# The last stage's product of ratios and row sums: groups of four batches, one contraction of 96 rows

## The chip, the cores and the metric

One Trainium2 chip, one of its cores. The metric is the device time of one execution in microseconds (us), as the median of three runs. The instruction engines are named as the profile names them: PE (matmul), PEld (its weight loads), DVE, ACT, POOL, and SP, which here only issues DMAs.

## The reference, cut to what matters

Queries x (32 batches of 100 rows, 512 wide) attend to a context (32 batches of 722 rows) in 8 heads of 128. There is no softmax between query and key: the mixed similarity is a weighted sum of a cosine term and a product of ratios, so the sum over the keys can be taken first.

```
q_ratio = 2 min(q_var, 1) / (q_var + 1)          # one number per head and query row; k_ratio likewise
var_component = einsum('hqn,hqm->hqnm', q_ratio, k_ratio)
mixed = cw * cosine_sim + vw * cov_component + ww * var_component
out = einsum('hqnm,hqmd->hqnd', mixed, f_v) @ w_out.T + b_out
x = x + out;  x = x + layernorm(x) @ W[idx] + b[idx]
```

The part of `out` that comes from `var_component` has rank one for each head and batch: the query's ratio times a row `sum over keys of k_ratio * f_v`, which after `w_out` is one row of 512 for each (batch, head). There are 32 x 8 = 256 such rows, called rank rows here. For a query row of batch b, the eight rank rows of batch b count, each weighted by the row's ratio of that head.

## The kernel before, in words

Every product with 16-bit operands is done three times: each operand is split into a high and a low half, and high x high, high x low and low x high are added in PSUM (`split_product`, lines 202 to 206).

The program has a first stage (weights, queries), a long stage over 192 key tiles, a short passage in which the small network that gives cw, vw, ww is worked out on a few rows, and the last stage, which begins at about 1541 us and is what the change touches. It runs over 25 output tiles of 128 query rows (`out_step` on each engine, i = 0 to 24, k = i mod 2 chooses between two buffers). The order on each engine is the order of the code; engines meet by semaphores only.

PE for tile i: the eight heads' products with the scaled output weights (24 matmuls of 128x512, L204 to L206 with `wh`), among them after head 1 the transposes of the ratios of tile i+1 (`out_turn_ratios`, L832) and after head 4 the four transposes of the normalised rows of tile i-1 (`out_turn`, L196); then the product of ratios and rank rows into the same PSUM bank (L204 to L206, `bank<-scratch`), which ends the bank and raises `b_o`; then the second layer's product for tile i-1 (`out_routed`, 12 matmuls, `fh` and `fl`), which waits for `b_lo`.

The ratios' product before: POOL (`out_ratios`, L596) multiplies the tile's eight ratios by a mask `batch_of` that says to which batch a row belongs, over 16 batches: 128x128 numbers `zf`. PE turns them (L832), ACT makes the high half `zh` (`out_ratios_high`, L1128), DVE the low half `zl` (`out_ratios_low`, L1452). The 256 rank rows lie in two groups of 128 (16 batches x 8 heads), as halves `rh` and `rl`. A tile meets one group, tile 12 both (`groups_of`), so there are 26 x 3 = 78 matmuls.

Beside this, DVE makes the low half of the next tile's left operand (`out_u_low`, L1417; ACT makes the high half, `out_u_high`, L1103), then `out_rest` for tile i-1 (L1440, raises `b_lo`), `out_finish` for tile i-2, then `out_residual` (L1424) and the moments of tile i; ACT normalises tile i (L1112). POOL adds the bias to the residual rows (`out_bias`, L588) after its `out_ratios` of the next tile. SP loads the residual rows of tile i (`out_step`, L512) once tile i-2's bias has been added.

Before tile 0, ACT makes eight high halves of the output weights (L1261) and then the two of the rank rows (L1265), and DVE the low halves in the same order (L1706, L1710); PE's heads of tile 0 wait for these one by one (`x_wol`), its ratios' product for both low halves of the rank rows (`x_rl`). The rank rows themselves come from PE's products on `smask` (`rank_product`, L924), which raise `x_rb` group by group.

Of the kernel before, what the change touches and what calls it, by code (L numbers as in the profile page):

```python
# [27 lines left out]
P = 128  # L28
# [7 lines left out]
def build(nc, x, ctx_1024, ln_g, ln_b, w_in, wp_w1, wp_b1, wp_ln_g, wp_ln_b, wp_w2, wp_b2,  # L36
# [21 lines left out]
    G1 = SPLIT // P * P  # L58
    MID = SPLIT // P
    assert QT * P == NR and NG == 2 and NR - G1 == QG and QT % 2 == 1 and MID % 2 == 0 and KT % 2 == 0  # L60

# [3 lines left out]
    with ExitStack() as ctx:  # L65
# [3 lines left out]
        def sem(name):  # L69
            return ctx.enter_context(nc.semaphore(name))  # L70
# [42 lines left out]
        def col(c, n=P):  # L113
            return cf[0:n, c:c + 1]
# [26 lines left out]
        def wait(eng, s, v):  # L141

            if v <= 0:
                return
            eng.wait_ge(s, v)
# [222 lines left out]
        tiled = cv.f32(P)  # L368
        batch_of = cv.f32((QT + 1) * BH).rearrange("p (i b) -> p i b", b=BH)
        assert cv.at <= at_fsb  # L370
# [36 lines left out]
        bo = cv.f32(DIM)  # L407
        zf = cv.f32(NG * P).rearrange("p (g b k) -> p g b k", g=NG, k=H)
        zh = cv.f16(2 * NG * P).rearrange("p (s g n) -> p s g n", s=2, g=NG)
        zl = cv.f16(2 * NG * P).rearrange("p (s g n) -> p s g n", s=2, g=NG)  # L410
        ld_bo = sem("ld_bo")
# [17 lines left out]
        with nc.Block() as block:  # L429
            @block.sync  # L430
            def _(sp):
# [84 lines left out]
            def _(pool):  # L516
# [73 lines left out]
                def out_ratios(i, groups):  # L590

                    wait(pool, z_t, i)
                    for g in groups:
                        mask = batch_of[:, i + g, :]
                        ratios = qr[:, i, :]
                        last = nc.gpsimd.tensor_tensor(zf[:, g], mask.unsqueeze(2).to_broadcast([P, BH, H]),  # L596
                                                       ratios.unsqueeze(1).to_broadcast([P, BH, H]), ALU.mult)
                    last.then_inc(z_f, 1)
# [92 lines left out]
                link(pool.memset(batch_of, 1.0))  # L691
                for e0, e1, shift in ((0, MID + 1, 0), (MID + 1, QT + 1, -P - SPLIT)):
                    part = batch_of[:, e0:e1, :]
                    link(pool.affine_select(out=part, in_=part, compare_op=ALU.is_ge, fill=0.0, base=P * e0 + shift,
                                            pattern=[[P, e1 - e0], [-NQ, BH]], channel_multiplier=1))
                    link(pool.affine_select(out=part, in_=part, compare_op=ALU.is_ge, fill=0.0, base=NQ - 1 - P * e0 - shift,
                                            pattern=[[-P, e1 - e0], [NQ, BH]], channel_multiplier=-1))
                out_ratios(0, (0,))
                pool.wait_ge(o_max, 1)
# [13 lines left out]
            def _(pe):  # L713
# [114 lines left out]
                def out_turn_ratios(i, k, groups):  # L828
                    pe.wait_ge(z_f, i + 1)
                    wait(pe, z_l, i)  # L830
                    for g in groups:
                        last = nc.tensor.transpose(ZT[:, (2 * k + g) * P:(2 * k + g) * P + P], zf[:, g].rearrange("p b k -> p (b k)"), ident[:, :])  # L832
                    last.then_inc(z_t, 1)
# [123 lines left out]
                key_apply(NB - 1, 1)  # L957
                out_turn_ratios(0, 0, (0,))
                pe.wait_ge(net_dve, DIAG_READY)
# [5 lines left out]
                def out_step(i, k, groups):  # L965
# [13 lines left out]
                    for g in groups:  # L979
                        last = split_product(OO[k], P, zh[:, k, g, :], zl[:, k, g, :], rh[:, g, :], rl[:, g, :], False, g == groups[-1])  # L980
                    last.then_inc(b_o, 1)
# [7 lines left out]
            def _(act):  # L989
# [134 lines left out]
                def out_ratios_high(i, k, groups):  # L1124
                    act.wait_ge(z_t, i + 1)
                    wait(act, b_o, i - 1)
                    g, n = groups[0], len(groups)
                    nc.scalar.activation(zh[:, k, g:g + n, :], ZT[:, (2 * k + g) * P:(2 * k + g + n) * P].rearrange("p (g n) -> p g n", g=n),  # L1128
                                         ACT.Copy).then_inc(z_h, 1)
# [125 lines left out]
                out_u_high(0, 0)  # L1255
                out_ratios_high(0, 0, (0,))

                act.wait_ge(net_to_act, AW_READY)
                act.wait_ge(net_pe, GLOBAL_READY)
                for h in range(H):  # L1260
                    nc.scalar.activation(wo(wh, h), woT[:, h, :], ACT.Copy, scale=aw[:, 0, h:h + 1]).then_inc(x_woh, 1)  # L1261
                for g in range(NG):
                    act.wait_ge(x_rb, g + 1)
                    act.wait_ge(net_to_act, WROW_READY)
                    nc.scalar.activation(rh[:, g, :], RB[g][:, :], ACT.Copy, scale=wrow).then_inc(x_rh, 1)  # L1265

                def out_step(i, k, groups):
# [18 lines left out]
            def _(dve):  # L1286
# [162 lines left out]
                def out_ratios_low(i, k, groups):  # L1449
                    dve.wait_ge(z_h, i + 1)  # L1450
                    g, n = groups[0], len(groups)
                    nc.vector.tensor_tensor(zl[:, k, g:g + n, :], ZT[:, (2 * k + g) * P:(2 * k + g + n) * P].rearrange("p (g n) -> p g n", g=n),  # L1452
                                            zh[:, k, g:g + n, :], ALU.subtract).then_inc(z_l, 1)

# [243 lines left out]
                out_u_low(0, 0)  # L1698
                out_ratios_low(0, 0, (0,))
# [3 lines left out]
                v.tensor_scalar(wrow, wrow, col(US), None, ALU.mult).then_inc(net_to_act, 1)  # L1703
                for h in range(H):
# [3 lines left out]
                for g in range(NG):  # L1708
                    dve.wait_ge(x_rh, g + 1)
                    v.scalar_tensor_tensor(out=rl[:, g, :], in0=RB[g][:, :], scalar=wrow, in1=rh[:, g, :],  # L1710
                                           op0=ALU.mult, op1=ALU.subtract).then_inc(x_rl, 1)

# [42 lines left out]
```

## Time and profile before

| what | us |
|---|---|
| median of three runs (lowest to highest) | 1776.61 (1773.41 to 1776.88) |
| profiled execution, its own time | 1775.47 |
| span, first to last instruction | 1773.8 |
| PE busy over the span | 1707.4 (96%) |
| DVE, POOL, ACT busy | 1411.8, 1287.3, 1123.7 |
| fp16 matmul of 128x512 (L204), mean length | 0.381 |
| fp16 matmul of 128x132 (L784, key stage), mean length | 0.220 |

The length of a matmul is longer than the distance from its start to the next start, since matmuls are pipelined: what one costs is read from the starts. In brackets behind an instruction stands the idle time of its engine before it and what ended that. A line with xN is a run of N instructions and its length that of the whole run.

### The profile page before, as it was taken

How to read it: one execution, taken by the hardware profiler on the slowest of the kernel's cores; microseconds unless marked ns; L12 is line 12 of the kernel's file. 1: busy time of each engine (PE TensorE's matmuls, PEld its weight loads, DVE VectorE, ACT ScalarE, POOL GpSimd, SP SyncE). 2: the span in 40 equal slices, each digit the busy share in tenths (PEclk: the TensorE clock that was granted, in tenths of full speed). 3: DMA queues.
4: the chain of work that ended last, by engine and by line, in shares of the span. 5: the costliest groups of instructions: out<-in, count | busy, mean ns of one | idle time of the engine just before them, and what ended most of it. 6: DMA issues, size and time to landing. Idle time of an engine off the chain costs nothing.

```text
span 1773.8 us, 38719 instructions
## 1 busy us (share of the span) xinstructions
PE 1707.4 (96%) x10980; PEld 972.9 (55%) x10980; DVE 1411.8 (80%) x5609; ACT 1123.7 (63%) x3324; POOL 1287.3 (73%) x3288
## 2 busy tenths in 40 slices
PE   2789999999999999999999999999999999899998
PEld 1455555555555555555555555555555555444444
DVE  6567778788888888888888888888888888666665
ACT  4566666677776777766777767766777666433332
POOL 4465558898888888888888888888888888312111
PEclk9999999999999999999999999999999999899999
DMA  6223323333333333333333333333333332011111
GB/s 171 59 60 78 89 48 76 69 80 79 79 78 77 76 78 81 77 77 79 78 76 77 79 79 77 80 75 78 75 81 78 76 78 66 13 54 60 60 60 42
DMA packets 267712, 131.00 MB, mean 74 GB/s; under 512 B 231954, under 2 KB 232109, under 8 KB 267500
## 3 DMA queue, kind: packets, MB, share of 16 engines
q1 hardware_dynamic: 263752, 121.72, 30.2%
q10 hardware_dynamic: 3748, 6.82, 1.0%
q8 instruction: 89, 1.46, 0.3%
q14 instruction: 123, 1.01, 0.2%
HBM read 67.12 MB, written 6.55 MB: 42 GB/s over the span
## 4 chain that ended last, share of the span: by engine, by line
PE 85%; DVE 5%; POOL 4%; issue 4%; ACT 1%; DMA 1%; SPq 0%; ACTq 0%; POOLq 0%; DVEq 0%
PE bank L204 23%; PE bank L205 23%; PE bank L206 23%; PE bank L784 5%; PE bank L786 5%; PE bank L811 3%; PE bank L800 1%; PE bank L728 1%; DVE scratch L1385 1%; PE bank L196 1%; POOL scratch L573 1%; DVE hb L218 1%; PE bank L924 1%; DMA scratch<-in_ctx_dram 0%; PE bank L741 0%
## 5 line engine op out<-in xcount | busy, mean ns | idle before, releaser
L204 PE MATMUL bank<-wh,scratch 128*128 128x512 f16 (+1 forms) x1936 | 736.7, 381 | 15.2 <-DMA scratch<-scratch 11.8
L205 PE MATMUL bank<-wl,scratch 128*128 128x512 f16 (+1 forms) x1936 | 736.3, 380 | 0.0
L206 PE MATMUL bank<-wh,scratch 128*128 128x512 f16 (+1 forms) x1936 | 736.1, 380 | 0.0
L1081 ACT ACTIVATE scratch<-bank,rc 128x128 f16<-128x128 f32 (+1 forms) x1536 | 417.2, 381 | 51.8 <-DVE rc L1377 51.8
L1385 DVE SCALAR_TENSOR_TENSOR scratch<-bank,rc,scratch 128x128 f16<-128x128 f32 (+1 forms) x1536 | 412.4, 341 | 44.1 <-ACT scratch L1081 44.0
L573 POOL TENSOR_TENSOR scratch<-scratch,cf 128x512 f16<-128x512 f16 (+1 forms) x384 | 394.4, 1048 | 16.3 <-ACT scratch L1081 13.4
L218 DVE BATCH_NORM_STATS2 hb<-bank 128x6 f32<-128x128 f32 (+1 forms) x1736 | 363.3, 276 | 35.9 <-PE bank L206 34.8
L206 PEld LDWEIGHTS bank<-wh,scratch 128*128 128x128 f16 (+1 forms) x1936 | 195.1, 101 | 225.2 <-issue 3.3
L204 PEld LDWEIGHTS bank<-wh,scratch 128*128 128x128 f16 (+1 forms) x1936 | 195.7, 101 | 196.7 <-DMA scratch<-scratch 15.9
L205 PEld LDWEIGHTS bank<-wl,scratch 128*128 128x128 f16 (+1 forms) x1936 | 195.1, 101 | 178.7 <-issue 3.5
L544 POOL TENSOR_TENSOR scratch<-xh,scratch 128x512 f16<-128x512 f32 x192 | 221.8, 1155 | 0.0
L784 PE MATMUL bank<-scratch 128*128 128x132 f16 (+1 forms) x1536 | 197.1, 220 | 3.2 <-POOL scratch L565 3.2
L786 PE MATMUL bank<-scratch 128*128 128x130 f16 (+1 forms) x1536 | 196.9, 220 | 0.0
L784 PEld LDWEIGHTS bank<-scratch 128*128 128x128 f16 (+1 forms) x1536 | 149.9, 98 | 27.3 <-issue 6.3
L1047 ACT ACTIVATE xh<-scratch,aff 128x511 f32<-128x511 f32 x192 | 163.3, 850 | 0.5 <-DVE aff L1356 0.5
L1061 ACT ACTIVATE hb<-hb 128x16 f32<-128x16 f32 x192 | 43.0, 224 | 190.1 <-DVE hb L218 190.1
L786 PEld LDWEIGHTS bank<-scratch 128*128 128x128 f16 (+1 forms) x1536 | 149.2, 97 | 22.4 <-issue 0.7
L1343 DVE BATCH_NORM_STATS2 bst<-scratch 128x6 f32<-128x512 f32 x192 | 128.0, 667 | 10.6 <-DMA scratch<-in_ctx_dram 10.5
L596 POOL TENSOR_TENSOR scratch<-scratch,qr 128x128 f32<-128x128 f32 x26 | 10.8, 416 | 172.8 <-PE bank L832 172.7
L1056 ACT ACTIVATE scratch<-xh 128x512 f16<-128x512 f32 x192 | 120.9, 630 | 6.1
L1097 ACT ACTIVATE qu<-bank 128x400 f32<-128x400 f32 x64 | 32.3, 504 | 108.1 <-PE bank L811 108.1
L1372 DVE TENSOR_REDUCE ss<-hb 128x8 f32<-128x32 f32 x192 | 35.4, 185 | 69.8 <-ACT hb L1061 69.8
(253 smaller groups left out, 2364.1 us busy)
## 6 DMA issues: line engine op xcount, KB each, us to landing
scratch<-in_ctx_dram SPq DMA_DIRECT2D x160, 256.0 KB, 2.9
scratch<-in_x_dram SPq DMA_DIRECT2D x50, 256.0 KB, 2.6
scratch<-scratch SPq DMA_TRANSPOSE x434, 2.5
out_dram<-scratch ACTq DMA_DIRECT2D x25, 256.0 KB, 2.0
scratch<-in_ctx_dram SPq DMA_DIRECT2D x32, 164.0 KB
qu<-in_L_xattn_w_in_dram SPq DMA_DIRECT2D x4, 512.0 KB, 7.4
qu<-in_L_xattn_w_out_dram SPq DMA_DIRECT2D x1, 2048.0 KB, 11.1
qu<-in_L_ffn_W_dram SPq DMA_DIRECT2D x1, 768.0 KB
```

The costliest lines, as they stand in the source:

```text
L204: nc.tensor.matmul(bank[0:n, :], hi, w_hi, start=start, stop=False, skip_group_check=True)
L205: nc.tensor.matmul(bank[0:n, :], hi, w_lo, start=False, stop=False, skip_group_check=True)
L206: return nc.tensor.matmul(bank[0:n, :], lo, w_hi, start=False, stop=stop, skip_group_check=True)
L218: last = nc.vector.bn_stats(hb[0:n, par, half * HH + k, :], bank[0:n, k * D:k * D + D])
L544: nc.gpsimd.tensor_tensor(xhl[0:n, k, :], xh[0:n, k, :], xhh[0:n, k, :], ALU.subtract).then_inc(k_lo, 1)
L573: nc.gpsimd.tensor_tensor(kq[0:n, k, hs, :], kh[0:n, k, hs, 2:RC], col(HALF, n).unsqueeze(2).to_broadcast([n, HH, D]), ALU.mult).then_inc( ...
L784: nc.tensor.matmul(bank[:, at + 2:at + MC], kq[0:n, k, h, :], kh[0:n, k, h, 2:MC], start=(t % KT == 0 and h % MB == 0), stop=False, skip_g ...
L786: last = nc.tensor.matmul(bank[:, at:at + RC], kl[0:n, k, h, :], kh[0:n, k, h, 0:RC], start=False, stop=end, skip_group_check=True)
L1047: nc.scalar.activation(xh[0:n, k, 0:DIM - 1], cin[0:n, t % KT, 0:DIM - 1], ACT.Identity, bias=aff[0:n, k, 1:2], scale=aff[0:n, k, 0:1]).th ...
L1081: last = nc.scalar.activation(kh[0:n, k, h, 2:RC], bank[0:n, n_h * D:n_h * D + D], ACT.Copy, scale=rc[0:n, k, h:h + 1])
L1343: nc.vector.bn_stats(bst[0:n, k, :], cin[0:n, t % KT, :]).then_inc(k_bn, 1)
L1385: last = nc.vector.scalar_tensor_tensor(out=kl[0:n, k, h, :], in0=bank[0:n, n_h * D:n_h * D + D], scalar=rc[0:n, k, h:h + 1], in1=kh[0:n, ...
```

## The change

The 32 batches are taken in eight groups of four (4 batches x 8 heads = 32 rows). A tile of 128 rows meets one group, and seven tiles (3, 6, ... 21) meet two, so there are 32 pairs of tile and group. The mask product `zf` now has the 32 columns three times over (96), so that after the transpose the same ratios stand on rows 0 to 31, 32 to 63 and 64 to 95. ACT writes the high half of all 96 rows into `zs`; DVE replaces rows 32 to 63 by the low half. The rank rows are stacked to match, in `rs`: high, high, low. One matmul with a contraction of 96 rows then does what three did.

`rs` is filled by 24 DMAs from `rh` and `rl` (12 for each of the two old groups), which SP issues ahead of the load for tile 2. `rs` lies where `smask` lay, so the first of them waits until both `rank_product` groups are done. ACT and DVE make the halves of rank group 0 after the fourth head's weights and not after the eighth.

```
+                def stack_rank_rows(g):
+                    sp.wait_ge(x_rb, NG)
+                    per = P // FR
+                    sp.wait_ge(x_rh, g + 1)
+                    for q in range(per):
+                        for part in (0, 1):
+                            sp.dma_start(rs[part * FR:part * FR + FR, g * per + q, :], rh[q * FR:q * FR + FR, g, :]).then_inc(ld_rs[g], 16)
+                    sp.wait_ge(x_rl, g + 1)
+                    for q in range(per):
+                        sp.dma_start(rs[2 * FR:3 * FR, g * per + q, :], rl[q * FR:q * FR + FR, g, :]).then_inc(ld_rs[g], 16)
                 def out_step(i, k, groups):
+                    if i == 2:
+                        for g in range(NG):
+                            stack_rank_rows(g)
...
-            return (0,) * (i <= MID) + (1,) * (i >= MID)
+            return [(g, i - (FT - 1) * g) for g in range(NF) if 0 <= i - (FT - 1) * g < FT]
...
-                    for g in groups:
-                        mask = batch_of[:, i + g, :]
+                    for s, (g, t) in enumerate(groups):
+                        mask = batch_of[:, g, t, :]
...
-                    if i == 0:
-                        pe.wait_ge(x_rl, 2)
-                    for g in groups:
-                        last = split_product(OO[k], P, zh[:, k, g, :], zl[:, k, g, :], rh[:, g, :], rl[:, g, :], False, g == groups[-1])
+                    for s, (g, t) in enumerate(groups):
+                        pe.wait_ge(ld_rs[g // (P // FR)], 16 * 3 * (P // FR))
+                        last = nc.tensor.matmul(OO[k][:, :], zs[0:3 * FR, k, s, :], rs[0:3 * FR, g, :], start=False, stop=(s == len(groups) - 1),
+                                                skip_group_check=True)
...
                 for h in range(H):
                     nc.scalar.activation(wo(wh, h), woT[:, h, :], ACT.Copy, scale=aw[:, 0, h:h + 1]).then_inc(x_woh, 1)
+                    if h == HH - 1:
+                        rank_high(0)
+                rank_high(1)
```

DVE's order is changed in the same way (`rank_low(0)` after the fourth head). The mask `batch_of` is made by two selects on 128 columns in place of four on 208.

## Rows read from the trace of the kernel before

**Rows 1.** Busy time by stretch: stretch, its length, busy us (instructions), PE clock, DMA.
```profile
core 0: us, PE busy (x) PEld busy (x) DVE busy (x) ACT busy (x) POOL busy (x), PEclk, DMA share, GB/s
...
1530.00:1536.00 6.00, 6.00 (x25) 3.95 (x25) 2.80 (x21) 1.44 (x3) 0.39 (x2) 0.72 0.00 0
...
1541.00:1548.60 7.60, 6.32 (x30) 2.37 (x28) 7.60 (x10) 6.35 (x10) 2.30 (x2) 1.00 0.12 36
...
1573.00:1618.00 45.00, 45.00 (x223) 22.19 (x222) 29.59 (x50) 14.52 (x25) 8.16 (x10) 1.00 0.18 59
```

**Rows 2.** Timeline of PE in one late tile: start us, length us, instruction.
```profile
1608.37 0.38 PE L204 MATMUL bank<-scratch 128*128 128x512 f16 x1
...
1609.02 0.38 PE L204 MATMUL bank<-fh,scratch 128*128 128x512 f16 x1
...
1612.90 0.27 PE L832 MATMUL bank<-ident,scratch 128*128 128x128 f32 x1
1613.02 0.38 PE L204 MATMUL bank<-wh,scratch 128*128 128x512 f16 x1
...
1617.98 0.38 PE L204 MATMUL bank<-fh,scratch 128*128 128x512 f16 x1
```

**Rows 3.** Timeline of PE at the last tile's end.
```profile
1762.04 0.38 PE L204 MATMUL bank<-fh,scratch 128*128 128x512 f16 x1
```

**Rows 4.** Timeline of DVE and POOL in the same late tile.
```profile
1609.22 0.75 DVE L1424 SCALAR_TENSOR_TENSOR scratch<-bank,cf,scratch 128x512 f32<-128x512 f32 x1 [0.61 <-PE bank L206]
...
1613.67 2.30 DVE L1417 SCALAR_TENSOR_TENSOR scratch<-qu,cf,scratch 128x1024 f16<-128x1024 f32 x1 [1.92 <-ACT scratch L1103]
...
1616.22 0.69 DVE L1440 TENSOR_TENSOR scratch<-bank,scratch 128x512 f16<-128x512 f32 x1
...
1613.26 0.41 POOL L596 TENSOR_TENSOR scratch<-scratch,qr 128x128 f32<-128x128 f32 x1 [7.33 <-PE bank L832]
1613.62 1.27 POOL L588 TENSOR_TENSOR scratch<-scratch 128x512 f32<-128x512 f32 x1
```

**Rows 5.** Timeline of PE in the key stage: a contraction of 82 rows.
```profile
1520.11 0.22 PE L784 MATMUL bank<-scratch 82*128 82x132 f16 x1
```

**Rows 6.** Timeline ahead of the stage: POOL's first mask product, PE's first turn.
```profile
1518.87 0.41 POOL L596 TENSOR_TENSOR scratch<-scratch,qr 128x128 f32<-128x128 f32 x1
...
1534.87 0.27 PE L832 MATMUL bank<-ident,scratch 128*128 128x128 f32 x1
```

**Rows 7.** Timeline of tile 0: halves of the weights, then what starts tile 1.
```profile
1538.71 5.01 ACT L1261 ACTIVATE wh<-woT,scratch 128x512 f16<-128x512 f32 x8 [1.94 <-DVE scratch L1701]
1539.46 6.55 DVE L1706 SCALAR_TENSOR_TENSOR wl<-woT,scratch,wh 128x512 f16<-128x512 f32 x8 [0.41 <-ACT wh L1261]
1547.26 1.27 DVE L1417 SCALAR_TENSOR_TENSOR scratch<-qu,cf,scratch 128x1024 f16<-128x1024 f32 x1
1548.59 0.39 PE L204 MATMUL bank<-wh,scratch 128*128 128x512 f16 x1 [0.30 <-DVE scratch L1417]
```

**Rows 8.** Timeline of SP in the first stage: what issuing one DMA takes.
```profile
5.65 0.28 SPq L441 DMA_DIRECT2D b1s<-in_L_xattn_wp_b_dram  x1
...
7.16 0.39 SPq L445 DMA_DIRECT2D qu<-in_L_xattn_w_out_dram  x1
...
39.78 1.19 SPq L465 DMA_TRANSPOSE scratch<-scratch  x1
```

**Rows 9.** DMA issues: tiles, engine, count, size, median us from issue to landing.
```profile
scratch<-in_x_dram SPq DMA_DIRECT2D x50, 256.0 KB, 2.6
...
out_dram<-scratch ACTq DMA_DIRECT2D x25, 256.0 KB, 2.0
```

**Rows 10.** Timeline of tile 1: POOL's bias, DVE's low half, PE's second layer.
```profile
1550.61 1.27 POOL L588 TENSOR_TENSOR scratch<-scratch 128x512 f32<-128x512 f32 x1
...
1553.09 1.28 DVE L1417 SCALAR_TENSOR_TENSOR scratch<-qu,cf,scratch 128x1024 f16<-128x1024 f32 x1 [1.92 <-ACT scratch L1103]
...
1555.23 0.10 PEld L204 LDWEIGHTS bank<-fh,scratch 128*128 128x128 f16 x1 [0.41 <-DVE scratch L1440]
```

More of the change, by code:

```diff
@@ L59, in build @@
     MID = SPLIT // P
+    FB = 4
+    FR = FB * H
+    NF = NB // FB
+    FT = -(-FB * NQ // P)
+    AHEAD = (FT - 1) * P - FB * NQ
     assert QT * P == NR and NG == 2 and NR - G1 == QG and QT % 2 == 1 and MID % 2 == 0 and KT % 2 == 0
@@ L592, in out_ratios @@
                     wait(pool, z_t, i)
-                    for g in groups:
-                        mask = batch_of[:, i + g, :]
+                    for s, (g, t) in enumerate(groups):
+                        mask = batch_of[:, g, t, :]
                         ratios = qr[:, i, :]
-                        last = nc.gpsimd.tensor_tensor(zf[:, g], mask.unsqueeze(2).to_broadcast([P, BH, H]),
-                                                       ratios.unsqueeze(1).to_broadcast([P, BH, H]), ALU.mult)
+                        last = nc.gpsimd.tensor_tensor(zf[:, s], mask.unsqueeze(1).unsqueeze(3).to_broadcast([P, 3, FB, H]),
+                                                       ratios.unsqueeze(1).unsqueeze(1).to_broadcast([P, 3, FB, H]), ALU.mult)
                     last.then_inc(z_f, 1)
@@ L691, in _ @@
                 link(pool.memset(batch_of, 1.0))
[L692 to L698, printed above, removed]
+                link(pool.affine_select(out=batch_of, in_=batch_of, compare_op=ALU.is_ge, fill=0.0, base=0,
+                                        pattern=[[AHEAD, NF], [P, FT], [-NQ, FB]], channel_multiplier=1))
+                link(pool.affine_select(out=batch_of, in_=batch_of, compare_op=ALU.is_ge, fill=0.0, base=NQ - 1,
+                                        pattern=[[-AHEAD, NF], [-P, FT], [NQ, FB]], channel_multiplier=-1))
+                out_ratios(0, groups_of(0))
                 pool.wait_ge(o_max, 1)
@@ L830, in out_turn_ratios @@
                     wait(pe, z_l, i)
-                    for g in groups:
-                        last = nc.tensor.transpose(ZT[:, (2 * k + g) * P:(2 * k + g) * P + P], zf[:, g].rearrange("p b k -> p (b k)"), ident[:, :])
+                    for s in range(len(groups)):
+                        at = (2 * k + s) * P
+                        last = nc.tensor.transpose(ZT[0:3 * FR, at:at + P], zf[:, s].rearrange("p c b k -> p (c b k)"), ident[:, :])
                     last.then_inc(z_t, 1)
@@ L1126, in out_ratios_high @@
                     wait(act, b_o, i - 1)
-                    g, n = groups[0], len(groups)
-                    nc.scalar.activation(zh[:, k, g:g + n, :], ZT[:, (2 * k + g) * P:(2 * k + g + n) * P].rearrange("p (g n) -> p g n", g=n),
+                    n = len(groups)
+                    nc.scalar.activation(zs[0:3 * FR, k, 0:n, :], ZT[0:3 * FR, 2 * k * P:(2 * k + n) * P].rearrange("p (s n) -> p s n", s=n),
                                          ACT.Copy).then_inc(z_h, 1)
@@ L1255, in _, with rank_high @@
                 out_u_high(0, 0)
-                out_ratios_high(0, 0, (0,))
+                out_ratios_high(0, 0, groups_of(0))
                 act.wait_ge(net_to_act, AW_READY)
                 act.wait_ge(net_pe, GLOBAL_READY)
-                for h in range(H):
-                    nc.scalar.activation(wo(wh, h), woT[:, h, :], ACT.Copy, scale=aw[:, 0, h:h + 1]).then_inc(x_woh, 1)
-                for g in range(NG):
+                def rank_high(g):
                     act.wait_ge(x_rb, g + 1)
@@ L1265, in _ @@
                     nc.scalar.activation(rh[:, g, :], RB[g][:, :], ACT.Copy, scale=wrow).then_inc(x_rh, 1)
+                for h in range(H):
+                    nc.scalar.activation(wo(wh, h), woT[:, h, :], ACT.Copy, scale=aw[:, 0, h:h + 1]).then_inc(x_woh, 1)
+                    if h == HH - 1:
+                        rank_high(0)
+                rank_high(1)
                 def out_step(i, k, groups):
@@ L1450, in out_ratios_low @@
                     dve.wait_ge(z_h, i + 1)
-                    g, n = groups[0], len(groups)
-                    nc.vector.tensor_tensor(zl[:, k, g:g + n, :], ZT[:, (2 * k + g) * P:(2 * k + g + n) * P].rearrange("p (g n) -> p g n", g=n),
-                                            zh[:, k, g:g + n, :], ALU.subtract).then_inc(z_l, 1)
+                    n, low = len(groups), slice(FR, 2 * FR)
+                    nc.vector.tensor_tensor(zs[low, k, 0:n, :], ZT[low, 2 * k * P:(2 * k + n) * P].rearrange("p (s n) -> p s n", s=n),
+                                            zs[low, k, 0:n, :], ALU.subtract).then_inc(z_l, 1)
                 def weights_low(n):
@@ L1703, in _, with rank_low @@
                 v.tensor_scalar(wrow, wrow, col(US), None, ALU.mult).then_inc(net_to_act, 1)
+                def rank_low(g):
+                    dve.wait_ge(x_rh, g + 1)
+                    v.scalar_tensor_tensor(out=rl[:, g, :], in0=RB[g][:, :], scalar=wrow, in1=rh[:, g, :],
+                                           op0=ALU.mult, op1=ALU.subtract).then_inc(x_rl, 1)
                 for h in range(H):
@@ L1707, in _ @@
                                            op0=ALU.mult, op1=ALU.subtract).then_inc(x_wol, 1)
[L1708 to L1711, printed above, removed]
+                    if h == HH - 1:
+                        rank_low(0)
+                rank_low(1)
                 def out_step(i, k, groups):
```

16 lines of the change are left out of this document (9 added, 7 removed).

## The prediction, made before the changed kernel was run

> **What bounds the kernel now.** I read the busy time by stretch first, because the change lives in the last stage alone. From 1573 to 1618 us PE is busy in 45.00 of 45.00 us at a granted clock of 1.00, while DVE has 29.59, ACT 14.52, POOL 8.16 [rows 1]. So there the stage lasts as long as PE has matmuls to start. Tile 0 is different: from 1541.0 to 1548.6 PE is busy 6.32 of 7.60 us and DVE 7.60 of 7.60, so DVE sets its end [rows 1].
>
> Then the timeline of PE in one late tile [rows 2]. From one tile's second layer to the next (1609.02 to 1617.98) is 8.96 us. The three matmuls of the ratios' product start from 1608.37 and the next starts at 1609.02: 0.65 us, 0.217 each. One turn of the ratios takes 0.12 (1612.90 to 1613.02).
>
> Then DVE and POOL in the same tile, to see what would be late next if PE were faster [rows 4]. The longest chain starts at the product's end: L1424 at 1609.22, the moments, ACT's normalise, then L1417 from 1613.67 for 2.30 us, and L1440 at 1616.22, which ends 0.69 later at 1616.91. PE's second layer, which waits for it, starts at 1617.98: 1.07 us of slack.
>
> **The change part by part, from tile 2 on.** The second layer of tile 0 starts at 1555.23 [rows 10], that of tile 23 at 1762.04 [rows 3]; between them PE is the bound. In this stretch lie the ratios' products of tiles 2 to 24: 23 tiles and one extra group at tile 12, so 24 x 0.65 = 15.6 us. After it there are 23 tiles and seven extra groups, 30 matmuls x 0.217 = 6.5 us. Saved: 9.1 us. The turns grow by six (seven extra groups in place of one): 6 x 0.12 = 0.7 us. Net 8.4 us.
>
> This takes 96 rows of contraction to cost no more to start than 128. The nearest row is a contraction of 82 rows: 0.22 us for 132 columns [rows 5], as the mean of that line over all key tiles. I take no extra; the other end is that each of the 30 costs two starts (another 6.5 us), for which no row speaks, and below nothing is excluded, since 512 columns still stream.
>
> Does DVE's chain stay hidden? A tile with one group loses two matmuls, 0.43 us, so the slack goes from 1.07 to 0.64. In the tile before a two-group turn POOL makes two mask products. One for 128 columns moves L588 by 0.36 us (1613.26 to 1613.62) [rows 4]; two of 96 columns are taken as 2 x 0.27 to 2 x 0.36, so L588 comes 0.2 to 0.36 later. L1417 starts with L588 and takes 2.30 us where it takes 1.27 alone [rows 4, 7], so it moves by the same amount: slack at least 0.28 in these seven tiles. ACT's and DVE's halves of 256 columns add some 0.13 in the tile after. So PE remains the bound, and no part of the 8.4 is given back. If the new mask product, with its broadcast over three copies, took twice as long (0.72 each), L588 would come 1.08 later, 0.44 past the slack, in seven tiles: 3.1 us back. If it took half, nothing more is gained.
>
> The end: after the product of tile 24 the order of work is what it was, so that all shifts with it.
>
> **Tile 0.** DVE's list is only reordered: eight low halves and two of rank rows, then L1417 at 1547.26, then tile 1 at 1548.59 [rows 7]. The sum of the list is unchanged, so tile 1 can start no earlier; the two matmuls saved in tile 0 are worth nothing. But the product now waits for twelve DMAs. Four of DVE's steps at 6.55/8 = 0.82 and four of ACT's at 5.01/8 = 0.63 stand ahead of rank group 0 [rows 7], so its high half is there at 1538.71 + 5 x 0.63 = 1541.9, its low half at 1539.46 + 5 x 0.82 = 1543.6. SP issues eight DMAs from 1541.9. Five issues in a row at the start of the kernel began from 5.65 to 7.16, 0.38 apart [rows 8]: eight end at 1544.9, later than the low half, so the last of twelve begins at 1541.9 + 11 x 0.38 = 1546.1. From issue to landing the rows have 2.0 us for a store and 2.6 for a load of 256 KB [rows 9]; 32 KB within SBUF is not shown. It lands at 1548.1 to 1548.7, and one matmul later tile 1 can start, at 1548.3 to 1548.9 against 1548.59: I take a loss of 0.1 us. At 0.3 apart it is nothing (a gain is excluded by L1417); at 0.6 apart, with 2.6 to land, it is 2.8 us.
>
> **Tile 1.** Here nothing is saved either: PE already waited for L1440 at 1555.23 [rows 10], and its chain starts from DVE's order, not from the product. And SP's queue is longer: the load for tile 2, and those behind it, are issued after 24 DMAs. At 0.38 that is 1551.0, landing at 1553.6; POOL's bias L588 for tile 2, which ran at 1550.61 while DVE's L1417 came at 1553.09 and took 1.28 [rows 10], would come just behind it. At 0.33 apart it lands at 1552.4, and L1417 is held by some 0.6 us. Behind L588 on POOL is only the mask of tile 4, not due before tile 3. I take 0.3 us; bounds 0 and 1.2.
>
> The rows show L1417 either 1.27 long, or 2.30 when L588 began 0.05 us ahead of it [rows 4, 7]: DVE stood still for POOL's instruction. The Trainium skill, "SBUF — State Buffer", section "Who interferes with whom", says of such pairs (a DVE instruction with two SBUF inputs beside a GpSimd one that reads SBUF) that whoever starts first keeps the shared port for its whole instruction. By that rule the loss in tile 1 is all or nothing by start order, 0 or nearly 1.27, where I take a mean; the sum would be 0.3 better or 0.9 worse. It speaks against the change, since both the longer queue on SP and the second mask on POOL move L588.
>
> **Parts at nothing.** The smaller mask work saves POOL time before 1518.87, but its first use on PE is at 1534.87 [rows 6]: hidden behind 16 us of other work, and would be hidden if it were longer. ACT's reordering is behind DVE's list. The loads of later tiles are due a tile later than they land.
>
> **The sum.** 8.4 - 0.1 - 0.3 = 8.0 us off the profiled execution's own 1775.47: 1767.5. The median of the runs is 1.14 us above that execution, so 1768.6. Differences of up to 0.2% (3.6 us) can't be told from no change.
>
> **The rivals.**
> *The stacking lands late (1771 to 1774).* SP's issues at 0.6 apart, or several landings behind one another, hold tile 0's product for 2 to 5 us. For it: 24 small DMAs in one queue. Against: the 0.28 to 0.39 us of the first stage's issues [rows 8]. With it PE stands still; after such a pause the clock can fall, as its mean of 0.72 from 1530 to 1536 shows [rows 1], which would be up to 1.7 us more. 1768.6 + 2.5 to 5.
>
> *DVE's chain becomes the bound (1771.7).* The dear mask product above: 1768.6 + 3.1. For it: 1.07 us is not much. Against: the three columns' copies are fewer elements in all than before per product.
>
> *Slower than before.* The twelve transfers are paid one behind another, c us each: landing at 1541.9 + 12c, and tile 1 starts 12c - 6.5 later. It eats the 8.0 from c = 1.2 on. That is the issue of a DMA transpose (1.19 us) [rows 8]; at a store's 2.0 [rows 9] it is 17.5 late, and the time some 1778 + 8 = 1786. Against: plain issues in the first stage followed each other in a quarter of that, and the code has no wait between them but the one for the low half. The Trainium skill, "DMA: Bandwidth & Descriptors", section "Rules for kernel authors", leans to this side: under 64 KB a transfer is mostly overhead, and small ones should be joined into one. By it alone one would expect the twelve to cost far more than their 0.4 MB; no run here shows 32 KB transfers in a row.
>
> *It doesn't do what it says.* If 96 rows cost two starts, 6.5 of the 9.1 are lost: 1775, no change.
>
> **How the numbers follow.** The forecast 0.74, late stacking 0.10, DVE's chain 0.06, slower 0.05, no change by the matmul's price 0.05. The forecast's own bounds are 8.4 + 0.2 and 8.4 - 2.8 - 1.2 at the worst, with about 1.5 us of scatter of medians: 1765.5 to 1772.5 also takes in DVE's chain and part of the late stacking, and leaves out 0.15 to 0.2. Faster by over 0.2% (below 1773.0): the forecast, DVE's chain and most of the late stacking, 0.88. Within: 0.07. Slower: 0.05.
>
> **What would show it.** Right: starts of 0.217 around the ratios' product and one matmul per group; tiles of 8.53 us with one group; PE busy in all of a stretch like 1573 to 1618; tile 1 starting near 1548.6, with no wait on a DMA ahead of the product of tile 0; L1440 ending at least 0.2 us before PE's second layer. Wrong: a wait of PE on a DMA over 1 us in tile 0; waits of PE for L1440 in late tiles; a distance after the 96-row matmul above 0.25; a start of tile 1 past 1551.

## The result and the profile after

The changed kernel takes 1772.88 us (median of 22 runs) where the kernel before takes 1776.64 (22 runs): a ratio of 0.9978, 95% interval 0.9971 to 0.9985. It is faster, by 3.8 us. The forecast was 8.0 us and 1768.6, and the result lies 0.4 us above the top of its range. One of the 22 executions took 3627.74 us, in a slow state, and stands outside the ratio; without it the median is 1772.28, at the top edge of the range and with little more than half of the gain that was forecast. The profiled execution has 1771.94 us of its own and a span of 1770.2, against 1775.47 and 1773.8.

The lines of the product are L1001 now (PE), L1444, L1479, L1467 and L1451 on DVE (L1417, L1452, L1440, L1424 before), L611 and L619 on POOL (L588 and L596). PE's helper, L204 to L206 before, is L209 to L211.

The stage was cut at the starts of four matmuls on PE: the first of tile 0, the first of tile 1, and the first of the second layers of tile 0 and of tile 23. The lengths between them, in us:

| stretch | before | after | difference |
|---|---|---|---|
| tile 0, to the start of tile 1 | 7.73 | 10.38 | +2.65 |
| tile 1, to the second layer of tile 0 | 6.64 | 8.63 | +1.99 |
| from there to the second layer of tile 23 | 206.81 | 198.49 | -8.32 |

The sum is -3.7 us, close to the 3.8 between the two medians. So the gain in the late tiles came as forecast, and more than half of it was lost in the first two tiles. Outside these stretches two differences cancel: the first matmul of tile 0 starts at 1539.26 instead of 1540.86, and the last matmul starts 3.91 instead of 2.38 us after the second layer of tile 24. They go with the granted clock there: from 1530 to 1536 us it was 0.72 before and 1.00 after, behind the second layer of tile 24 it was 1.00 before and 0.63 after. They are not the change's: an execution below that has the work of before (issue_probe) had 1.00 and 0.63 there too, starts tile 0 at 1537.73 and has 3.97 at the end.

Groups of instructions of the changed kernel from 1540 to 1774 us (line, engine, operation, count, then busy us and mean ns, then the idle time before them):

```profile
L1001 PE MATMUL bank<-scratch 96*128 96x512 f16 x32 | 11.2, 387 | 3.5 <-DMA scratch<-scratch 3.5
L619 POOL TENSOR_TENSOR scratch<-scratch,qr 128x96 f32<-128x96 f32 x30 | 10.4, 357 | 150.8 <-PE bank L854 150.8
```

There are 32 matmuls in place of 78, and PE stood for 3.5 us ahead of them, on a DMA. A mask product takes 0.36 us. The timeline of PE in the first two tiles (start, length):

```profile
1545.36 0.38 PE L211 MATMUL bank<-wh,scratch 128*128 128x512 f16 x1
...
1549.26 0.59 PE L1001 MATMUL bank<-scratch 96*128 96x512 f16 x1 [3.51 <-DMA scratch<-scratch]
...
1549.64 0.63 PE L209 MATMUL bank<-wh,scratch 128*128 128x512 f16 x1
...
1550.06 0.63 PE L210 MATMUL bank<-wl,scratch 128*128 128x512 f16 x1
...
1558.05 0.38 PE L1001 MATMUL bank<-scratch 96*128 96x512 f16 x1
...
1558.27 0.38 PE L209 MATMUL bank<-fh,scratch 128*128 128x512 f16 x1
```

All the 3.51 us lie ahead of the product of tile 0. Behind the wait the matmuls are 0.63 long and start 0.43 apart (1549.64 to 1550.06); in tile 1's own product, at 1558.05, they are 0.38 long and 0.22 apart again, as in [rows 2]. Busy time by stretch, with the columns of [rows 1]:

```profile
1545.70:1549.20 3.50, 0.04 (x1) 0.00 (x0) 1.30 (x2) 0.01 (x1) 0.00 (x0) 0.86 0.19 52
1549.20:1555.20 6.00, 5.94 (x15) 2.30 (x16) 2.93 (x7) 2.31 (x4) 0.67 (x2) 0.51 0.19 49
...
1573.00:1618.00 45.00, 45.00 (x226) 22.40 (x224) 29.75 (x53) 15.32 (x26) 10.48 (x12) 1.00 0.19 63
```

For 3.50 us no compute engine works but DVE, for 1.30. In the six after that PE is busy 5.94 and starts only 15 matmuls, at a granted clock of 0.51, that is nearly all the time at the lower level, 1.2 instead of 2.4 GHz. In the late tiles PE is busy all the time at 1.00, as before.

What PE waited for is the queue of SP, whose timeline has each row as so many issues in a row:

```profile
1540.25 5.08 SPq L525 DMA_DIRECT2D scratch<-scratch  x8
...
1545.38 2.49 SPq L528 DMA_DIRECT2D scratch<-scratch  x4
1547.97 5.80 SPq L525 DMA_DIRECT2D scratch<-scratch  x8
1553.81 2.49 SPq L528 DMA_DIRECT2D scratch<-scratch  x4
1556.34 8.21 SPq L535 DMA_DIRECT2D scratch<-in_x_dram  x4
```

Eight issues take 5.08 us and four 2.49: 0.63 each, where the forecast took 0.38 from the loads at the kernel's start [rows 8]. The twelve that the product waits for end at 1547.87. Their median time from issue to landing is 1.8 us:

```profile
scratch<-scratch SPq DMA_DIRECT2D x24, 32.0 KB, 1.8
```

### The profile page after: what moved, and what is told of

The parts are those of the page before. It is cut to its first block, busy times and chain, and to the rows that moved or that the text cites. A ratio compares the mean times of both kernels' runs of the same rounds, so it can differ in the third digit from the quotient of the medians.

```text
span 1770.2 us, 38693 instructions
## 1 busy us (share of the span) xinstructions
PE 1699.7 (96%) x10940; PEld 968.1 (55%) x10940; DVE 1409.8 (80%) x5609; ACT 1123.0 (63%) x3324; POOL 1290.7 (73%) x3292
## 4 chain that ended last, share of the span: by engine, by line
PE 84%; POOL 5%; DVE 4%; issue 4%; DMA 1%; ACT 1%; SPq 0%; ACTq 0%; POOLq 0%; DVEq 0%
PE bank L209 22%; PE bank L210 22%; PE bank L211 22%; PE bank L805 5%; PE bank L807 4%; PE bank L832 3%; PE bank L821 1%; PE bank L749 1%; DVE scratch L1412 1%; POOL scratch L596 1%; DMA scratch<-in_ctx_dram 1%; POOL scratch L567 1%; PE bank L201 1%; DVE hb L223 1%; PE bank L762 0%
## 5 line engine op out<-in xcount | busy, mean ns | idle before, releaser
L209 PE MATMUL bank<-wh,scratch 128*128 128x512 f16 (+1 forms) x1936 | 738.1, 381 | 15.7 <-DMA scratch<-scratch 12.1
L211 PE MATMUL bank<-wh,scratch 128*128 128x512 f16 (+1 forms) x1936 | 737.2, 381 | 0.0
L596 POOL TENSOR_TENSOR scratch<-scratch,cf 128x512 f16<-128x512 f16 (+1 forms) x384 | 394.3, 1048 | 17.3 <-ACT scratch L1103 14.6
L211 PEld LDWEIGHTS bank<-wh,scratch 128*128 128x128 f16 (+1 forms) x1936 | 195.4, 101 | 226.0 <-issue 4.6
L209 PEld LDWEIGHTS bank<-wh,scratch 128*128 128x128 f16 (+1 forms) x1936 | 196.0, 101 | 197.8 <-DMA scratch<-scratch 16.6
L619 POOL TENSOR_TENSOR scratch<-scratch,qr 128x96 f32<-128x96 f32 x32 | 11.1, 357 | 158.3 <-PE bank L854 158.3
```

The lines of the kernel that those rows point to most:

```text
L209: nc.tensor.matmul(bank[0:n, :], hi, w_hi, start=start, stop=False, skip_group_check=True)
L211: return nc.tensor.matmul(bank[0:n, :], lo, w_hi, start=False, stop=stop, skip_group_check=True)
L596: nc.gpsimd.tensor_tensor(kq[0:n, k, hs, :], kh[0:n, k, hs, 2:RC], col(HALF, n).unsqueeze(2).to_broadcast([n, HH, D]), ALU.mult).then_inc( ...
```

## The experiments

Theory: the gain of 8.3 in the late tiles stands; the twelve issues at 0.63 us keep PE waiting in tile 0, and the pause costs a second time in tile 1 through the clock. Rivals: the landing is slow and not the issue; tile 1's loss comes from another wait; the product itself saves less than it seems.

### own_groups: wait only for the group that is needed

On the changed kernel, the DMAs are issued group of four batches by group (high, high, low). The product of group 0, in tile 0, waits for its three DMAs alone; those of groups 1 to 3 wait for the next nine, the others for the second twelve, which SP now issues only once the first three have landed.

```diff
                     sp.wait_ge(x_rb, NG)
+                    if g == 1:
+                        sp.wait_ge(ld_rs[0], 48)
                     per = P // FR
                     sp.wait_ge(x_rh, g + 1)
                     for q in range(per):
+                        done = ld_rs[g == 0 and q > 0]
                         for part in (0, 1):
-                            sp.dma_start(rs[part * FR: ...], rh[...]).then_inc(ld_rs[g], 16)
-                    sp.wait_ge(x_rl, g + 1)
-                    for q in range(per):
-                        sp.dma_start(rs[2 * FR:3 * FR, ...], rl[...]).then_inc(ld_rs[g], 16)
+                            sp.dma_start(rs[part * FR: ...], rh[...]).then_inc(done, 16)
+                        if q == 0:
+                            sp.wait_ge(x_rl, g + 1)
+                        sp.dma_start(rs[2 * FR:3 * FR, ...], rl[...]).then_inc(done, 16)
...
-                        pe.wait_ge(ld_rs[g // (P // FR)], 16 * 3 * (P // FR))
+                        pe.wait_ge(ld_rs[0 < g < P // FR], 48 if g == 0 else 144 if g < P // FR else 240)
```

> The changed kernel, but SP issues the stacking DMAs group of four batches by group (high, high, low), and the product waits only for those it reads: tile 0 for three DMAs and not twelve. Theory 1 (the twelve issues of 0.63 us each hold tile 0's product for 3.5 us, and the clock falls in that pause): the third DMA is issued by about 1542.0 and lands 1.9 us later, before the heads of tile 0 end at 1545.6; no wait of PE on a DMA; tile 1 starts when DVE's low half is there, 7.5 us after tile 0 and not 10.4; clock 1.00 in tile 1, whose start to the second layer of tile 0 takes 6.6 us and not 8.6. In sum 4.6 us less than the changed kernel: 1768.2 us, a ratio to the kernel before of 0.9953. Rival 2 (the pause is there for another reason, such as DVE's residual or the bank): the pause stays above 2 us and the time within 1 us of the changed kernel's 1772.9. Rival 3 (the pause is the DMAs, but the clock would fall in this passage anyway): pause gone, clock still near 0.5 in tile 1, 1770.2 us.

Measured: 1768.81 us, ratio 0.9962 (0.9948 to 0.9976). Tile 0 takes 7.51 us, tile 1 7.12, the late tiles 198.50. The stretches of tile 0 and tile 1, and three rows of the timeline of DVE in tile 1 (L1447, L1482 and L1470 are L1444, L1479 and L1467 of the changed kernel):

```profile
1537.20:1544.60 7.40, 5.83 (x27) 2.13 (x25) 7.40 (x9) 6.38 (x10) 2.08 (x2) 1.00 0.14 38
1544.60:1551.70 7.10, 6.34 (x30) 2.88 (x30) 4.59 (x12) 2.79 (x5) 0.67 (x2) 1.00 0.18 48
```

```profile
1549.41 1.29 DVE L1447 SCALAR_TENSOR_TENSOR scratch<-qu,cf,scratch 128x1024 f16<-128x1024 f32 x1 [1.92 <-ACT scratch L1128]
1550.73 0.28 DVE L1482 TENSOR_TENSOR scratch<-bank,scratch 32x128 f16<-32x128 f32 x1
1551.04 0.69 DVE L1470 TENSOR_TENSOR scratch<-bank,scratch 128x512 f16<-128x512 f32 x1
```

DVE is busy 7.40 of 7.40 us in tile 0 again, and the clock stays at 1.00 through both. With the wait gone the gain is 7.5 us and what remains of the loss is in tile 1: 7.12 against 6.64.

### filled_wait: the same wait, with PE kept busy

On the changed kernel; sixteen matmuls into a bank that is written anew later stand ahead of tile 0's product.

```diff
                     pe.wait_ge(z_l, i + 1)
+                    if i == 0:
+                        for n in range(16):
+                            nc.tensor.matmul(FF[1][:, :], uh[:, k, 0, :], wo(wh, 0), start=True, stop=True, skip_group_check=True)
```

> The changed kernel with 16 matmuls of 128x512 more on PE ahead of tile 0's product of ratios (into a bank that is not in use yet), so that PE works through most of its wait for the DMAs. Theory 1: the product starts as late as before (about 10 us after tile 0's first matmul), but the clock stays at 1.00 in tile 1, so that from the start of tile 1 to the second layer of tile 0 is 6.6 us and not 8.6: 2.0 us less than the changed kernel, 1770.9. Rival 3 (the clock falls in this passage for another reason than the pause): clock near 0.5 again and the time unchanged at 1772.9, or longer.

Measured: 1769.46 us, ratio 0.9968 (0.9958 to 0.9979). The stretches of tile 0, of the wait and of tile 1:

```profile
1538.33:1545.00 6.67, 5.84 (x28) 2.37 (x27) 6.67 (x9) 6.42 (x10) 2.08 (x2) 1.00 0.13 36
1545.00:1548.20 3.20, 3.20 (x16) 1.27 (x13) 1.07 (x2) 0.00 (x0) 0.00 (x0) 1.00 0.19 51
1548.20:1555.40 7.20, 6.59 (x32) 2.98 (x31) 4.29 (x10) 2.79 (x5) 0.67 (x2) 1.00 0.20 52
```

Tile 0 is nearly as long as in the changed kernel, 10.13 us against 10.38, as the DMAs are the same. But PE worked in the pause, the clock stayed at 1.00, and tile 1 takes 7.03 us instead of 8.63. So 1.60 of tile 1's 1.99 are the clock's answer to the pause and come back when PE has work in it. The median came out 1.4 us below its forecast, and why is open: the runs of this kernel reach from 1767.05 to 1773.98 us.

### late_halves: is the order of the halves needed?

On own_groups, with the rank rows' halves after all eight heads.

```diff
                 for h in range(H):
                     nc.scalar.activation(wo(wh, h), ...)
-                    if h == HH - 1:
-                        rank_high(0)
+                rank_high(0)
                 rank_high(1)
...
-                    if h == HH - 1:
-                        rank_low(0)
+                rank_low(0)
                 rank_low(1)
```

> As own_groups, but ACT and DVE make the halves of the rank rows after all eight heads' weights, as in the kernel before: the reordering alone is taken back. Theory 1: the high half comes 4 x 0.63 = 2.5 us later, the low half 4 x 0.8 = 3.3 us later (about 1545.2 on the changed kernel's time axis), so the third DMA is issued at about 1545.2 and lands at 1547.1; DVE's low half for tile 1 is ready at 1546.7, so tile 1 starts some 0.6 us later than in own_groups, a pause of 1.5 us, clock kept or lost by chance: 0.6 to 2.6 us more than own_groups. Rival: the reordering is worth nothing, the same time within 0.3 us.

Measured: 1767.46 us, ratio 0.9958 (0.9944 to 0.9972), not to be told from own_groups by the medians. In the trace tile 0 takes 8.20 us against 7.51, with the clock at 1.00 and tile 1 at 7.03. Of the waits from 1538 to 1556 us the one ahead of the product is

```profile
PE bank L1004 <- DVE scratch L1481: 2.1, 1, 2.1
```

L1004 is the product. The DVE instruction that this row names is the low half of tile 1's ratios; tile 0's had been made at 1537.31, so by the code it was the third DMA, issued at 1545.84, that the product of tile 0 waited for. The early halves are worth 0.7 us in tile 0, and 0.6 over both tiles, the low end of what was expected and small beside the 2.65. And this wait, of 2.1 us, did not bring the clock down, where 3.51 did.

### issue_probe: what an issue costs, by itself

On the kernel before, SP issues five bursts of four DMAs whose data nobody reads, in late tiles.

```diff
+                def probe(n, rows_of, dst_of):
+                    for m in range(4):
+                        sp.dma_start(dst_of(m), rows_of(m)).then_inc(ld_pr, 16)
+                    sp.wait_ge(ld_pr, 64 * n + 64)
...
+                    if i == 6:
+                        probe(0, lambda m: wp_w1[0:32, :], ...)
+                    if i == 8:
+                        probe(1, lambda m: half[0:32, :], ...)
```

The third has 128 rows within SBUF, the fourth 8 rows within SBUF, the fifth 128 rows from DRAM.

> The kernel before with five bursts of four DMAs that SP issues in the last stage and whose data nobody reads, each after the one before has landed: 32 rows of 1 KB from DRAM (step 6), 32 rows from SBUF to SBUF (8), 128 rows from SBUF to SBUF (10), 8 rows from SBUF to SBUF (12), 128 rows from DRAM (14). It asks why a stacking DMA took SP 0.63 us where I had counted 0.38. Theory A (the price is that of a source in SBUF): 0.63 apart in the three bursts within SBUF whatever the rows, 0.33 to 0.40 in the two from DRAM. Theory B (the price goes with the rows, or with few rows): it differs between 8, 32 and 128 rows. Theory C (a DMA behind another in a full queue costs 0.63 whatever it moves, and the first of a burst less): all bursts alike, 0.6 from the second on. Landing 1.8 to 1.9 us for 32 rows in all. The time stays that of the kernel before within 0.3%, since PE waits for none of it.

The timeline of SP (start, length of the burst, how many):

```profile
1558.43 1.77 SPq L520 DMA_DIRECT2D scratch<-in_L_xattn_wp_w_dram  x4
...
1576.32 2.54 SPq L520 DMA_DIRECT2D scratch<-scratch  x4
...
1594.24 3.35 SPq L520 DMA_DIRECT2D scratch<-scratch  x4
...
1612.16 2.81 SPq L520 DMA_DIRECT2D scratch<-scratch  x4
...
1631.44 1.86 SPq L520 DMA_DIRECT2D scratch<-in_L_xattn_wp_w_dram  x4
```

From DRAM an issue takes 0.44 us for 32 rows and 0.47 for 128. Within SBUF it takes 0.64 for 32 rows, 0.70 for 8 and 0.84 for 128, where one of the four was 1.48 long and the other three 0.53 to 0.60. So the number of rows makes no difference that shows, and for a transfer into SBUF it is dearer to come from SBUF than from DRAM: 0.63 is the plain price of the issues in the changed kernel. A source in SBUF alone does not make it dear: ACT's 25 stores from SBUF to DRAM (L1122) took 0.34 to 0.37 us each to issue in the kernel before. Why a transfer with both ends in SBUF costs SP more is open. It is no effect of what else runs in tile 0 either, since these bursts ran later, between 1558 and 1633 us. The one execution took 1774.03 us.

### stack_only: the cost without the gain

On the kernel before: the 24 DMAs, their place in the order of work and the wait for them are added, and the product stays at three matmuls of 128 rows per group.

```diff
+                    if i == 2:
+                        for g in range(NG):
+                            stack_rank_rows(g)
                     wait(sp, b_resb, i - 1)
...
                     for g in groups:
+                        pe.wait_ge(ld_rs[g], 16 * 12)
                         last = split_product(OO[k], P, zh[:, k, g, :], ...)
```

> The kernel before with the stacking alone: the 24 DMAs, the waits for them ahead of the product of ratios in tiles 0 and 12, and the halves of rank group 0 after the fourth head; the product stays 78 matmuls on two groups and reads nothing of what was stacked. Theory 1 (in the changed kernel the stacking costs 4.6 us and the product gives 8.3): about 10.4 us from the first matmul of tile 0 to tile 1 in place of 7.7, clock near 0.5 for some 5 us after it, tile 1 to the second layer of tile 0 up to 2 us longer; in sum 3 to 5 us slower than the kernel before, 1780.5, ratio 1.002. Rival 2 (the product itself gives less than 8.3 and the stacking costs nothing): the same as the kernel before, 1776.3.

Measured: 1782.26 us against 1776.26, ratio 1.0034 (1.0020 to 1.0048): slower, by 6.0 us, where 3 to 5 had been expected. The late tiles take 206.80 us, as before; tile 0 has +3.77 and tile 1 +1.83. Its stretches around the wait:

```profile
1545.00:1550.00 5.00, 1.43 (x5) 0.54 (x5) 1.25 (x2) 0.11 (x1) 0.00 (x0) 0.73 0.21 56
1550.00:1555.00 5.00, 5.00 (x16) 1.98 (x15) 2.48 (x7) 2.31 (x4) 0.41 (x1) 0.59 0.15 40
```

The same pause and a like fall of the clock. Tile 0 loses 1.1 us more than in the changed kernel, of which three starts in place of one behind the wait, at the lower clock, are 2 x 0.43. The low half lies here where it lay before, so tile 1's 1.83 owes nothing to its place. So the change is a gain of 8.3 in the late tiles and a loss of about 4.6 at the stage's start; the loss has now been seen without the gain, and own_groups has the gain with most of the loss gone.

### loads_first: the rest of the queue

On own_groups: the load for tile 2 goes ahead of the stacking, and rank group 1, which tile 12 needs first, is split in step 4 and stacked in step 7.

```diff
                 def out_step(i, k, groups):
-                    if i == 2:
-                        for g in range(NG):
-                            stack_rank_rows(g)
                     wait(sp, b_resb, i - 1)
                     sp.dma_start(res[:, k, :], xf[rows(i), :]).then_inc(b_ld[k], 16)
+                    if i == 2:
+                        stack_rank_rows(0)
+                    if i == 7:
+                        stack_rank_rows(1)
```

> As own_groups, and: SP issues tile 2's load ahead of the stacking, and the halves of rank group 1 (first read at tile 12) are made in step 4 and stacked in step 7. DVE's list before tile 1 is one instruction of 0.74 us shorter, so tile 1 starts 0.7 us earlier than in own_groups, if PE's heads of tile 0 are not later: they end at 1545.6 and the low half for tile 1 would be ready at 1546.0, so 0.7 is expected. The bias of tile 2 runs near 1551 again and does not wait for a DMA; worth 0 on PE. In sum 0.7 less than own_groups: 1767.5. Rival (DVE's list does not set the start of tile 1): the same as own_groups.

Measured: 1767.19 us, ratio 0.9958 (0.9943 to 0.9974), within the interval of own_groups. Tile 0 takes 6.86 us instead of 7.51, because a low half of the rank rows has left DVE's list there; tile 1 stays at 7.12. SP's longer queue was therefore not what tile 1 still loses.

### low_first and best_low: the last 0.5 us of tile 1

In own_groups DVE's low half (L1482) starts 0.03 us after L1447 ends (1549.41 + 1.29 = 1550.70, then 1550.73), and L1470 starts 0.03 after it ends. Before, behind the L1417 of [rows 10], both started 0.08 ahead of the end of the one in front:

```profile
1554.29 0.28 DVE L1452 TENSOR_TENSOR scratch<-bank,scratch 128x128 f16<-128x128 f32 x1
1554.49 0.68 DVE L1440 TENSOR_TENSOR scratch<-bank,scratch 128x512 f16<-128x512 f32 x1
```

The Trainium skill, "VectorE: DVE Perf Modes", section "Two Vector instructions with no wait between them", states a model for this: an instruction is held until all earlier ones have finished if one of its inputs starts in another group of 32 partitions than the last input that was read from the same memory (SBUF or PSUM), or its output in another than the last output there. The low half now lies in rows 32 to 63 and its neighbours start at row 0. As the second factor holds the high part in the first two copies, the low half can as well lie in rows 0 to 31:

```diff
-                    n, low = len(groups), slice(FR, 2 * FR)
+                    n, low = len(groups), slice(0, FR)
```

> own_groups with one edit: the low half of the ratios lies in rows 0 to 31 of the stack instead of rows 32 to 63; the number of elements is the same. In own_groups DVE's low half starts 0.03 us after its predecessor's end, and its successor 0.04 after its own, where before both started 0.08 us ahead of that end. Theory A: DVE holds the pair because its operands start at row 32 while the instructions beside it start at row 0; at row 0 both overlap again, four times 0.11 us in tile 1, which goes from 7.12 to 6.68 us (before: 6.64). Theory B: it is the 32 partitions, wherever they start: tile 1 stays at 7.12 us. Tiles 2 to 24 stay at 198.50 us under both, since PE sets their pace.

> loads_first with the same edit. Theory A: tile 1 from 7.12 to 6.68 us, tile 0 stays at 6.86, the median 0.4 us under that of loads_first (1767.19), 1766.8, which a comparison of medians can't tell from it; against the kernel before 0.9945 to 0.996. Theory B: all as in loads_first.

The timeline of DVE in tile 1 of low_first:

```profile
1549.57 1.28 DVE L1447 SCALAR_TENSOR_TENSOR scratch<-qu,cf,scratch 128x1024 f16<-128x1024 f32 x1 [1.92 <-ACT scratch L1128]
1550.77 0.27 DVE L1482 TENSOR_TENSOR scratch<-bank,scratch 32x128 f16<-32x128 f32 x1
1550.97 0.67 DVE L1470 TENSOR_TENSOR scratch<-bank,scratch 128x512 f16<-128x512 f32 x1
```

L1482 has 32 partitions as before and starts 0.08 us ahead of L1447's end, and L1470 0.07 ahead of its. Tile 1 takes 6.62 us in both kernels, against 7.12 without the edit: the size of the operation was not it, its place was, and the rule agrees. low_first took 1765.15 us in its one execution, and best_low takes 1765.87, ratio 0.9939 (0.9925 to 0.9952), with 6.71 us in tile 0 and 198.51 in the late tiles. Its interval overlaps that of loads_first, so that it is faster than that one rests on the trace. It is faster than both kernels of the case: its interval lies below 0.9971, the lower end of the changed kernel's.

## Why the prediction was right or wrong

**The product from tile 2 on: right.** -8.32 us against -8.4. One start for 96 rows is 0.22 us (1558.05 to 1558.27), and PE is busy in 45.00 of 45.00 us.

**Tile 0: the step that failed.** It is the term "issues 0.38 apart" in the sum for the twelve DMAs. The rest of that sum held: the high half was there 0.99 us after tile 0's first matmul (forecast 1.04), the low half came before the eight issues had ended, and the landing took 1.8 to 2.0 us, its low end. But eleven issues at 0.63 are 6.9 us and not 4.2. That is 2.75 of difference, and tile 0 lost 2.65 where 0.1 had been taken. The row was the nearest in kind of instruction, but it was of loads from DRAM, and the issues here are within SBUF. The upper bound, 0.6 apart and 2.8 us (2.7 by its own terms), was in the text. Its price of an issue is what happened; that its 2.8 lies so near the 2.65 is in part luck, as it reckoned with 2.6 for the landing, which took 2.0, and with one matmul at full clock, 0.22, from the product to tile 1, where it was 0.38 at the lower clock. It was put aside because the plain issues at hand, the first stage's loads, were all between 0.28 and 0.41 long.

The Trainium skill, "DMA: Bandwidth & Descriptors", section "Rules for kernel authors", spoke on the right side with its advice to join small transfers: here twenty-four of 32 KB cost 0.63 us each on the queue. What it would have made of the time by itself, slower than before, did not come, as the transfers were not paid one behind another: their landings overlapped.

**Tile 1: wrong in size and in cause.** 0.3 us had been taken for POOL's L611 standing in the way of DVE's L1444. That meeting did not happen: the load came so late that L611 started only after L1444 had run (1554.34 to 1555.62):

```profile
1559.33 1.27 POOL L611 TENSOR_TENSOR scratch<-scratch 128x512 f32<-128x512 f32 x1 [5.96 <-DMA scratch<-in_x_dram]
```

What tile 1 lost in the changed kernel is PE's own work at the lower clock: from 1549.64 to the second layer at 1558.27 PE has no wait, and twelve of the heads' matmuls take some 0.43 to the next start, where 0.22 is the price at full clock. L1467, for which that layer waits, ends at 1557.62, 0.65 ahead of it; the low half before it (L1479) ended at 1555.93, and DVE then stood 1.00 us:

```profile
1556.93 0.69 DVE L1467 TENSOR_TENSOR scratch<-bank,scratch 128x512 f16<-128x512 f32 x1 [1.00 <-ACT scratch L1140]
```

So the place of the low half costs nothing there. It shows once the clock is up. Of the 1.99, filled_wait gave back 1.60, and the 0.39 that stay in it have two main parts. Between the starts of L1447 and L1470 pass 1.63 us, where it was 1.40 before, for the low half's place; and the residual rows (L1454) start 0.20 us after tile 1's first matmul instead of 0.06, as the product that they wait for now starts right ahead of that matmul. In own_groups, where DVE sets the end of tile 0 again, the place is worth 0.5 (low_first). Neither the clock's part nor the place was in a step of the forecast's own sum.

**The rival of the late stacking** named the pause, its 2 to 5 us, the clock's further 1.7 and a time of 1771 to 1774. That is what came in tiles 0 and 1, by the issues and not by the landings, and it had a chance of 0.10. The clock's part was priced in the rival and left out of the upper bound of the forecast's own tile 0, so the bad end of that step was 2.8 where it should have been 4.5, and with that the range would have reached some 1774.

**The tiles ahead of a turn with two masks: right in the result, wrong in the mechanism.** Two masks were to move L611 and, with it, L1444. The timeline of DVE and POOL in such a tile, and in the two with a single mask that follow it:

```profile
1580.31 1.34 DVE L1444 SCALAR_TENSOR_TENSOR scratch<-qu,cf,scratch 128x1024 f16<-128x1024 f32 x1 [1.92 <-ACT scratch L1125]
...
1588.85 2.36 DVE L1444 SCALAR_TENSOR_TENSOR scratch<-qu,cf,scratch 128x1024 f16<-128x1024 f32 x1 [1.92 <-ACT scratch L1125]
...
1597.62 2.12 DVE L1444 SCALAR_TENSOR_TENSOR scratch<-qu,cf,scratch 128x1024 f16<-128x1024 f32 x1 [1.92 <-ACT scratch L1125]
...
1580.53 2.25 POOL L611 TENSOR_TENSOR scratch<-scratch 128x512 f32<-128x512 f32 x1
...
1588.86 1.26 POOL L611 TENSOR_TENSOR scratch<-scratch 128x512 f32<-128x512 f32 x1
...
1597.40 1.27 POOL L611 TENSOR_TENSOR scratch<-scratch 128x512 f32<-128x512 f32 x1
```

With two masks DVE starts first, takes 1.34 us, and it is POOL that takes 2.25; with one they start together and DVE takes 2.36, or POOL starts 0.22 us earlier and DVE takes 2.12. So the second mask sets DVE free. The Trainium skill, "SBUF — State Buffer", section "Who interferes with whom", has it that the first to start keeps the port. The first and the last pair, with starts 0.22 us apart, agree; in the middle pair DVE is the one that is held although its start is given 0.01 us earlier, so a near tie is not decided by these starts. The prediction quoted that rule and then did not apply it here. The slack of PE's second layer behind L1467 is 0.46 to 0.81 us where 0.28 to 0.64 was forecast, so that PE stays the bound all the same.

**The rivals that did not come:** DVE's chain as the bound (a mask product takes 0.36 us and not 0.72), the transfers one behind another, and two starts for 96 rows.

## What to carry to other kernels

Where many small DMAs stand ahead of a wait, take the price of an issue from a row with the same source and destination, multiply it by the number, and let the reader wait for the one piece that it needs. A pause of the engine that sets the pace is paid twice when its clock falls: 3.5 us of waiting cost 1.6 more in the tile behind it. A small operation put into other partitions than its neighbours can lose its overlap with them, which is free to avoid when the layout is still open.

## What the runs showed of the hardware

- An issue by SP takes 0.64 us for 32 rows within SBUF and 0.44 from DRAM, and 8 rows cost no less than 32 (0.70). A load of 256 KB for a later tile took 0.33 in the same run (median of 25), and a store of 256 KB from SBUF to DRAM, issued by ACT, 0.34 in the kernel before, so the price goes neither by bytes nor by a source in SBUF alone.
- A DVE instruction on rows 32 to 63 between others that start at row 0 lost 0.11 us of overlap on each side; two of them lengthened tile 1 of own_groups by 0.50 us.
- PE's granted clock was 0.51 over the six us after 3.51 us without work, and stayed at 1.00 after a wait of 2.1.
